# Turning a second layer's keys with DMA transposes, with one row per tile and two banks for the first maxima

## The edit

- A DMA transpose on the sync queue turns each half of a group of four tiles from `h_val` to `h_key`. The transposes on TensorE and the copies on ScalarE are gone. The maxima of the third phase's queries, the first to read `h_key`, wait for all 26.
- `h_val` loses its column of ones and is stored as two dense halves. The sums of weights of layer 1 now come from the sum of the averages' 128 columns divided by 128 (the rows carry a constant 1 added to a row of mean zero).
- ScalarE scales ten rows in nine tiles at even distance, to tile 50; before it scaled four in three tiles. The fp16 split of a group follows its last row.
- The maxima of the first phase alternate between two PSUM banks, and their plan and that of the statistics is laid anew; GpSimd takes fewer of the low halves (27 in place of 36), VectorE the rest.

```diff
-        h_val = sb("h_val", [128, NT, VW], F16)
+        h_val = sb("h_val", [128, 2, NT, D], F16)
-        P0_LOW = [t for t in range(4, 49) if t not in (9, 10, 11, 18, 19, 20, 30, 31, 32)]
-        COL_AT = (8, 17, 29)
+        P0_LOW = [t for t in range(4, 49) if t not in (9, 10, 11, 19, 20, 21, 33, 34, 35) and t % 4 != 2]
+        COL_AT = (8, 18, 32)
...
-            if ph == 0 and 6 <= i < 46:
-                n = [2 if m > 9 and m % 3 == 0 else 1 for m in range(6, 46)]
+            if ph == 0 and 6 <= i < 43:
+                n = [2 if m > 11 and m % 2 == 0 and m < 41 else 1 for m in range(6, 43)]
...
+        def row_at(t):
+            return 5 + t * 9 // 10
+        def split_at(g):
+            return row_at(span(g)[0] + span(g)[1] - 1) + 1
...
+            sp.wait_ge(sem("k_lo"), NG)
+            for g in range(NG + 1):
+                t0, n = span(g)
+                sp.wait_ge(sem("prep_split"), g + 1)
+                for half in range(2):
+                    sp.dma_start(h_key[:, half, t0:t0 + n, :], h_val[:, half, t0:t0 + n, :].rearrange("p t d -> p (t d)"),
+                                 transpose=True).then_inc(sem("h_turned"), 16)
...
-            def prep_out(g):
-                act.wait_ge(sem("ht_ps"), g + 1)
-                nc.scalar.copy(h_key[:, :, t0:t0 + n, :].rearrange("p s t d -> p s (t d)"),
-                               b7[:, :].bitcast(F16).rearrange("p (s w) -> p s w", s=2)[:, :, 0:n * D]).then_inc(sem("ht_out"), 1)
...
+                if ph < 2:
+                    inv = V.reciprocal(inv.unsqueeze(3), sums[:, :, :, D:D + 1])
+                else:
+                    link(V.reduce_sum(inv, sums[:, :, :, 0:D], axis=AX.X))
+                    link(V.tensor_scalar(small[:, 16:20], small[:, 16:20], 1.0 / D, None, ALU.mult))
+                    inv = V.reciprocal(small[:, 16:20], small[:, 16:20])
...
-                two = ph > 0
-                if c >= 1 + two:
-                    pe.wait_ge(sem("mx"), c - 1 if two else c)
-                bank, n = (bk[c % 2] if two else b6), 512 if g < NG else TAILW
+                if c >= 2:
+                    pe.wait_ge(sem("mx"), c - 1)
+                bank, n = bk[c % 2], 512 if g < NG else TAILW
...
-            def turn_h(g):
-                for half, c0 in ((0, C_F), (1, C_L)):
-                    for j in range(n):
-                        o = half * 512 + j * D
-                        last = T.transpose(b7[:, :].bitcast(F16)[:, o:o + D], h_val[:, g * GRP + j, c0:c0 + D], ident16[:, :])
-                last.then_inc(sem("ht_ps"), 1)
...
-                        pe.wait_ge(sem("ht_out"), NG + 1)
+                        pe.wait_ge(sem("h_turned"), 32 * (NG + 1))
```

More of the change, by code:

```diff
@@ L116, in build @@
         rt = gt[:, :, :].rearrange("p a b -> p (a b)")[:, 0:8 * QT * NE].rearrange("p (i t e) -> p i t e", i=8, t=QT)
-        v_f = h_val[:, :, :].rearrange("p t v -> p (t v)")[:, 0:2 * NT * D].bitcast(F32).rearrange("p (t d) -> p t d", t=NT)
+        v_f = h_val[:, :, :, :].rearrange("p s t d -> p (s t d)").bitcast(F32).rearrange("p (t d) -> p t d", t=NT)
         k_f = h_key[:, :, :, :].rearrange("p s t d -> p (s t d)").bitcast(F32).rearrange("p (t d) -> p t d", t=NT)
@@ L164, in build @@
                 (19, 21, cwx[:, :, :])],
-               [(0, 12, h_val[:, :, :].rearrange("p t v -> p (t v)")[:, 0:24 * QH].bitcast(F32).rearrange(
+               [(0, 12, h_val[:, :, :, :].rearrange("p s t d -> p (s t d)")[:, 0:24 * QH].bitcast(F32).rearrange(
                    "p (t q) -> p t q", t=12)),
@@ L188, in build @@
         MX0, MXN = 24, 3
-        P0_LOW = [t for t in range(4, 49) if t not in (9, 10, 11, 18, 19, 20, 30, 31, 32)]
-        ACT_ROWS = list(range(NG + 1))
-        COL_AT = (8, 17, 29)
+        P0_LOW = [t for t in range(4, 49) if t not in (9, 10, 11, 19, 20, 21, 33, 34, 35) and t % 4 != 2]
+        COL_AT = (8, 18, 32)
         CW = 3
@@ L217, in mx_plan @@
         def mx_plan(ph, i):
-            if ph == 0 and 6 <= i < 46:
-                n = [2 if m > 9 and m % 3 == 0 else 1 for m in range(6, 46)]
+            if ph == 0 and 6 <= i < 43:
+                n = [2 if m > 11 and m % 2 == 0 and m < 41 else 1 for m in range(6, 43)]
                 k = sum(n[:i - 6])
-                return k, [((k + m) % (NG + 1), (k + m) // (NG + 1)) for m in range(n[i - 6])]
+                return k, [((k + m) % (2 * NG + 2) // 2, (k + m) // (2 * NG + 2) * 2 + (k + m) % 2) for m in range(n[i - 6])]
             if ph in (1, 2) and i >= MX0:
@@ L244, in span, with split_due @@
             return g * GRP, min(GRP, NT - g * GRP)
+        def row_at(t):
+            return 5 + t * 9 // 10
+        def split_at(g):
+            return row_at(span(g)[0] + span(g)[1] - 1) + 1
         def rows_due(i):
[L248 to L252, removed]
+            return [t for t in range(NT) if row_at(t) == i]
+        def split_due(i):
+            return [g for g in range(NG + 1) if split_at(g) == i]
         def stats_due(i):
-            n = [1 + (m % 2 if m < 8 else m < 15 if m < 17 else m % 4 == 0) for m in range(29)]
+            n = [1 + (m % 2 if m < 8 else m % 5 in (0, 2, 4) if m < 18 else m == 18) for m in range(32)]
             t0 = 8 + sum(n[:i])
@@ L373, in _ @@
                                         ALU.subtract).then_inc(sem("k_lo"), 1)
-            pool.wait_ge(sem("v_lo"), NG - 1)
-            nc.gpsimd.memset(h_val[:, :, C_ONE:C_ONE + 1], SPLIT).then_inc(sem("h_one"), 1)
             inv_root(1)
@@ L397, in prep_low @@
                 pool.wait_ge(sem("h_hi"), g + 1)
-                nc.gpsimd.tensor_tensor(h_val[:, t0:t0 + n, C_L:C_L + D], ctx_nat[:, t0:t0 + n, :],
-                                        h_val[:, t0:t0 + n, C_F:C_F + D], ALU.subtract).then_inc(sem("prep_split"), 1)
+                nc.gpsimd.tensor_tensor(h_val[:, 1, t0:t0 + n, :], ctx_nat[:, t0:t0 + n, :], h_val[:, 0, t0:t0 + n, :],
+                                        ALU.subtract).then_inc(sem("prep_split"), 1)
             def low_p(c):
@@ L406, in _ @@
             column(0)
-            for t in range(4, 51):
+            for t in range(4, 53):
                 if t in P0_LOW:
@@ L411, in _ @@
                     column(COL_AT.index(t) + 1)
-                if t % 3 == 2 and 0 <= t // 3 - 3 <= NG:
-                    prep_low(t // 3 - 3)
+                for g in split_due(t - 1):
+                    prep_low(g)
             pool.wait_ge(sem("prep_split"), NG + 1)
@@ L594, in prep_rows @@
                         act.wait_ge(sem("k_cols"), sum(t // GRP >= hi for _, hi in GROUPS) + 1)
[L595 to L598, removed]
+                    row = nc.scalar.activation(ctx_nat[:, t, :], ctx_nat[:, t, :], ACT.Identity, scale=ck[:, 3, t:t + 1],
+                                               bias=ck[:, 4, t:t + 1])
+                    if t % GRP == GRP - 1 or t == FULL:
+                        row.then_inc(sem("act_rows"), 1)
             def prep_split(g):
[L602 to L607, removed]
-                if g == 0:
-                    act.wait_ge(sem("h_one"), 1)
-                nc.scalar.copy(h_val[:, t0:t0 + n, C_F:C_F + D], ctx_nat[:, t0:t0 + n, :]).then_inc(sem("h_hi"), 1)
-            def prep_out(g):
-                t0, n = g * GRP, min(GRP, NT - g * GRP)
-                act.wait_ge(sem("ht_ps"), g + 1)
-                if g == 0:
-                    act.wait_ge(sem("k_lo"), NG)
-                nc.scalar.copy(h_key[:, :, t0:t0 + n, :].rearrange("p s t d -> p s (t d)"),
-                               b7[:, :].bitcast(F16).rearrange("p (s w) -> p s w", s=2)[:, :, 0:n * D]).then_inc(sem("ht_out"), 1)
+                t0, n = span(g)
+                act.wait_ge(sem("act_rows"), g + 1)
+                if g == 0:
+                    act.wait_ge(sem("v_lo"), NG - 1)
+                nc.scalar.copy(h_val[:, 0, t0:t0 + n, :], ctx_nat[:, t0:t0 + n, :]).then_inc(sem("h_hi"), 1)
             def w_high(k):
@@ L629, in main @@
                 for i in range(NT):
+                    c = NT * ph + i
                     exps(ph, i)
@@ L633, in main @@
                             query0(1, i // 2 - 1)
[L634 to L640, removed]
+                        for g in split_due(i):
+                            prep_split(g)
+                        prep_rows(rows_due(i))
+                        if i == 46:
                             shift(1)
                     elif ph < 3:
+                        for g in split_due(c):
+                            prep_split(g)
                         mid(ph - 1, i)
@@ L819, in max_g @@
                 V.reduce_max(mx[:, j, g:g + 1], bank[:, 0:n], axis=AX.X).then_inc(sem("mx"), 1)
[L821 to L829, removed]
             def w_low(k):
@@ L840, in averages @@
                 dve.wait_ge(sem("pv_done"), NT * (ph + 1))
-                inv = V.reciprocal(small[:, 16:20].rearrange("p (b k) -> p b k", b=2).unsqueeze(3),
```

(49 more changed lines are left out.)

## The computation

```python
# layer 0: attention over the raw context, then a gated FFN
x = x + tanh(g_xattn[0]) * L0_attention(x, ctx)
x = x + tanh(g_ffn[0]) * L0_ffn(x)
# layer 1: attention over the normalised context, masked
a = (ctx - mean(ctx)) / sqrt(var(ctx) + 1e-5)      # per row of 128
scores = q @ k(a).T / sqrt(128); scores[mask == 0] = -1e9
x = x + tanh(g_xattn[1]) * layernorm(softmax(scores) @ v(a))
x = x + tanh(g_ffn[1]) * moe(x)                    # 32 routed, 16 anchor, 1 shared
```

## Where the time went without the edit

| What | Value |
|---|---|
| Median of 3 runs | 537.81 us |
| Profiled execution, its time | 542.96 us |
| Profiled execution, its span | 541.2 us |
| PE busy over the span | 492.1 us (91%) |
| DVE, ACT, POOL busy | 387.3, 374.6, 218.5 us |
| From 100 to 110 us: PE, DVE, ACT, POOL busy | 9.72, 8.08, 10.00, 6.34 us |
| From 170 to 180 us: the same | 10.00, 7.44, 7.25, 1.38 us |
| `h_key` copy on ACT (L618), 60 to 160 us | 12 of 1,044 ns |
| Transposes on PE (L1312), 60 to 160 us | 96, 7.3 us busy, 3.6 us idle ahead of them |
| DVE waiting for PE ahead of the maxima (L819), 60 to 160 us | 24.5 us in 35 waits |

### Its profile

How to read it: one execution, slowest core, us unless ns; L and a number is a source line. 1 busy time by engine, 2 the same in 40 slices (tenths; PEclk the granted TensorE clock), 3 DMA queues, 4 the chain that set the end, 5 groups by cost and what they waited for, 6 DMA issues and landing times.

```text
span 541.2 us, 11717 instructions
## 1 busy us (share of the span) xinstructions
PE 492.1 (91%) x4680; PEld 326.3 (60%) x4680; DVE 387.3 (72%) x855; ACT 374.6 (69%) x680; POOL 218.5 (40%) x208
## 2 busy tenths in 40 slices
PE   4979999898989999999999999998999997779996
PEld 2646666565656676556666655566667754346664
DVE  4598568774566565996679699768855576997774
ACT  3553589998967785546899856778889945345553
POOL 3898477786761013550100355102000034346554
PEclk9899999998999999999999999999999997999999
DMA  8410000000009000000300000000059400029800
GB/s 293 95 14 1 2 1 1 1 3 0 2 0 188 15 1 0 1 1 2 101 2 1 1 2 2 1 2 1 2 113 215 94 0 2 0 58 207 176 2 21
DMA packets 20679, 21.97 MB, mean 41 GB/s; under 512 B 7980, under 2 KB 13584, under 8 KB 20368
## 3 DMA queue, kind: packets, MB, share of 16 engines
q1 hardware_dynamic: 20192, 20.82, 16.9%
q10 hardware_dynamic: 432, 0.39, 0.3%
HBM read 20.43 MB, written 0.79 MB: 39 GB/s over the span
## 4 chain that ended last, share of the span: by engine, by line
PE 68%; DVE 18%; ACT 5%; POOL 4%; issue 3%; DMA 1%; SPq 0%; POOLq 0%; ACTq 0%; DVEq 0%
PE acc L1298 7%; PE acc L1299 7%; PE acc L1300 7%; PE bk L1232 6%; PE sco L1267 6%; PE sco L1268 6%; PE sco L1269 6%; DVE mx L770 3%; DVE mx L819 3%; DVE p_lo L815 2%; ACT p_hi L587 2%; PE sco L1198 2%; PE sco L1444 2%; PE sco L1445 2%; PE sco L1446 2%
## 5 line engine op out<-in xcount | busy, mean ns | idle before, releaser
L815 DVE TENSOR_TENSOR p_lo<-p_f,p_hi 128x512 f16<-128x512 f32 x132 | 89.2, 691 | 50.6 <-ACT p_f L588 50.2
L819 DVE TENSOR_REDUCE mx<-bk 128x1 f32<-128x512 f32 (+1 forms) x156 | 98.5, 666 | 34.6 <-PE bk L1232 34.2
L403 POOL TENSOR_TENSOR p_lo<-p_f,p_hi 128x512 f16<-128x512 f32 x72 | 83.7, 1165 | 79.1 <-ACT p_f L588 79.1
L436 POOL TENSOR_TENSOR p_lo<-p_f,p_hi 128x512 f16<-128x512 f32 x42 | 48.9, 1164 | 106.4 <-ACT p_hi L663 106.4
L587 ACT ACTIVATE p_hi<-sco,ck 128x512 f16<-128x512 f32 (+1 forms) x102 | 70.8, 694 | 28.1 <-PE sco L1269 25.4
L587 ACT ACTIVATE p_hi<-sco 128x512 f16<-128x512 f32 (+1 forms) x102 | 63.2, 619 | 29.7 <-PE sco L1269 28.5
L1298 PE MATMUL acc<-h_val,p_hi 128*128 128x129 f16 (+1 forms) x408 | 74.5, 220 | 6.9 <-DVE p_lo L815 5.4
L1298 PE MATMUL acc<-c_val,p_hi 128*128 128x129 f16 (+1 forms) x408 | 75.1, 220 | 3.4 <-DVE p_lo L815 1.3
L1299 PE MATMUL acc<-c_val,p_hi 128*128 128x128 f16 (+1 forms) x408 | 75.0, 221 | 0.0
L1300 PE MATMUL acc<-c_val,p_lo 128*128 128x129 f16 (+1 forms) x408 | 74.9, 220 | 0.0
L1299 PE MATMUL acc<-h_val,p_hi 128*128 128x128 f16 (+1 forms) x408 | 74.4, 220 | 0.0
(11 more groups left out here) (278 smaller groups left out, 1282.6 us busy)
## 6 DMA issues: line engine op xcount, KB each, us to landing
ctx_nat<-in_ctx_dram SPq DMA_DIRECT2D x2, 1024.0 KB, 9.2
ctx_nat<-cw_rows SPq DMA_DIRECT2D x2, 1024.0 KB, 13.5
h_val<-cw_rows SPq DMA_DIRECT2D x2, 1024.0 KB, 14.2
ctx_nat<-cw_rows SPq DMA_DIRECT2D x2, 512.0 KB, 6.1
c_val<-cw_rows SPq DMA_DIRECT2D x2, 512.0 KB, 18.2
h_val<-cw_rows SPq DMA_DIRECT2D x2, 512.0 KB, 6.3
h_key<-cw_rows SPq DMA_DIRECT2D x2, 512.0 KB, 19.0
c_val<-cw_rows SPq DMA_DIRECT2D x4, 192.0 KB, 17.5
```

The lines of the kernel that those rows point to most:

```text
L403: nc.gpsimd.tensor_tensor(p_lo[:, c % GRP, :], p_f[:, c % GRP, :], p_hi[:, c % GRP, :], ALU.subtract).then_inc(sem("p_low_pool"), 1)
L436: nc.gpsimd.tensor_tensor(p_lo[:, s, :], p_f[:, s, :], p_hi[:, s, :], ALU.subtract).then_inc(sem("hid_lo"), 1)
L815: V.tensor_tensor(p_lo[0:n, s, :], p_f[0:n, s, :], p_hi[0:n, s, :], ALU.subtract).then_inc(sem("p_low"), 1)
L819: V.reduce_max(mx[:, j, g:g + 1], bank[:, 0:n], axis=AX.X).then_inc(sem("mx"), 1)
```

## A guess before measuring

ScalarE was taken to bound the first phase before, TensorE after. A gain of 11.8 us, less 2, 1.4 and 1.4 us, plus some tenths, was put at about 7.5 to 8.5 us net: 529.5 us, range 525.5 to 534.5.

## Timing with the edit

Run time went down by 1.3%.

The changed kernel takes 530.39 us, the median of 4 runs (529.58 to 535.92), against 537.57 us for the kernel before (4 runs, 536.43 to 538.96). The ratio is 0.9867 with a 95% interval of 0.9826 to 0.9907: 7.2 us, or 1.3%, faster.

What follows compares the result with a forecast made beforehand.

Steps and rivals of the forecast that it cites:

- ScalarE set the pace of the first phase: First phase, before the change: ScalarE has no gap between its instructions and sets the pace, 5.84 us per three tiles.
- the 0.91 us that the prediction had for the copy: First phase: ScalarE's key copy takes 0.91 us in each period of three tiles, from 99.60 to 100.51.
- The pace before was 1.95 us a tile: First phase, before the change: one period of three tiles takes 5.84 us, or 1.95 us a tile.
- TensorE would be the longest after it, at 1.64 us a tile: First phase, after the change: TensorE's score, maximum and quarter-size products sum to 1.64 us a tile, longer than ScalarE's work.
- put at 1.53 us a tile: First phase, after the change: ScalarE needs 0.96 + 2.05 / 3.6 = 1.53 us a tile.
- The second bank hides the reduction that TensorE waited for: First phase: a second bank hides the 0.70 us reduction that the next maximum product waited for.
- The first phase would gain 8.4 us: First phase: 11.8 us gained, less 2 us for nearly level engines and 1.4 us for rows on seven last tiles.
- Row sums cost 0.7 us at each of two ends, 1.4 us in all: Ends of third and fourth phases: a reduction and two small operations delay the averages, about 0.7 us visible each, 1.4 us.
- The DMA transposes would fit: Sync queue, about 80 to 195 us: 26 transposes of 128 KB may take 4.4 us each and are expected to fit.
- the slower outcome: Transposes at 6 us each end near 236 us, stall TensorE some 40 us; kernel about 570 us; chance of slower 0.09.
- 11.8 - 2 - 1.4 - 1.4: Whole kernel: 0.31 us on about 38 tiles, less nearly level engines, rows on seven last tiles, and row sums.
- the saved column: Products, without the column of ones: one column fewer is worth some tenths of a us.

## Afterwards

### Why the prediction came near, and where it missed

The main cause of the gain is that the second layer's keys no longer pass through TensorE and ScalarE in the first phase. With the DMA transposes, the dense values and the row sums that these need alone, one bank and the old plans kept, the kernel took 534.10 us against 540.47 us for the kernel before on the same chip, ratio 0.9887, which is 6.1 of the 7.2 us; its first phase went from 104.7 to 96.5 us.

- **ScalarE set the pace of the first phase: it did, but TensorE was nearly level with it.** Most periods of three tiles took 5.82 us before. With TensorE's transposes cut to an eighth and the copies kept, they took 5.83 us, the first phase was only 1.1 us shorter, and ScalarE was busy for 10.00 of 10 us in its stretches. With the copies gone and TensorE's transposes kept, they took 5.60 us, the first phase was 2.7 us shorter, and ScalarE waited 8.1 us for those transposes at the place of the copy, for TensorE had only gaps of 0.3 us left. With both gone and the old plans kept, they took 4.92 us, 0.90 us less than before, which is the 0.91 us that the prediction had for the copy, and the first phase was 8.2 us shorter.
- **The pace before was 1.95 us a tile: too low.** It was read from one undisturbed period of three tiles, and most periods are like it (5.82 us). Over tiles 20 to 40 the starts of the exponentials give 2.18, for tiles 20, 32 and 35 took 1.3 to 1.5 us more than their like. A part of that is a wait of 1.98 us of TensorE for a low half that GpSimd made late, at about 122 us, after which TensorE's granted clock was 0.64 from 124 to 126 us and 0.51 from 126 to 128 us. The change took this wait of TensorE away as well, though with the DMA transposes alone tile 32 took as long as before (4.10 and 4.03 us), while ScalarE waited 2.2 us for GpSimd's scale columns.
- **TensorE would be the longest after it, at 1.64 us a tile: this step failed.** The pace is 1.79 us, and VectorE sets it. The prediction put rates only to ScalarE and TensorE, while the new plan gives VectorE nine more subtractions, and those that fall on one of GpSimd's take up to 1.68 us in place of 0.69. With the maxima's reductions cut from 674 to 287 ns, the pace became 1.64 us, the very floor that the prediction had summed, and the first phase 5.1 us shorter. (ScalarE, put at 1.53 us a tile, was busy for 9.70 and 9.82 of 10 us in that kernel, so it was nearly level too.)
- **The second bank hides the reduction that TensorE waited for: only with the new plan.** With the old plan it brought nothing: the pace was 1.88 us with either, and the first phase, 1.7 us shorter in the trace, differed by 1.64 us ahead of tile 12, where TensorE's granted clock fell to 0.50 in one trace and not in the other, and by 0.02 us behind it. With the new one, going back to one bank cost 6.7 us in the first phase and nearly the whole gain (ratio 0.9982): the waits of TensorE's weight loads for the reductions rose from 3.4 to 17.2 us between 84 and 150 us.
- **The first phase would gain 8.4 us: it gained 11.1 us in the traces.** The two misses on the pace work against each other; the pace of before was worse than taken by 0.23 us a tile, that of after by 0.15. The clock fell once in the phase in either trace, at about 1.5 us each, so that is no part of it.
- **Row sums cost 0.7 us at each of two ends, 1.4 us in all: mis-sized.** It was 3.0 us in the traces, 2.0 in the fourth phase and 1.0 behind it. The sums delay the averages by 0.92 us. At the third phase's end this lengthened TensorE's wait from 0.78 to 1.70 us, and its granted clock fell to 0.50, half of its 2.4 GHz, for about 3 us. In four of the five kernels with the sums it fell there, and in the one with the DMA transposes alone it did not. Without the sums both costs were gone, 2.3 and 0.9 us.
- **The DMA transposes would fit: they did, with room.** Each of the 26 held the queue for 1.26 us and landed in 2.5; they could have taken 4.4. But the slower outcome was real: with 102 transposes of one tile each, one every 1.34 us, the keys came at about 217 us, TensorE stood for 14.7 us, and the kernel took 553.46 us against 539.33.

The gain in the first phase, 2.7 us larger than forecast, and the costs behind it, 1.6 us larger for the sums and 0.7 us in the second phase, nearly cancel. That is why 529.5 us came near the 530.39 us measured, and it is luck: the sum was better than its terms. Nor did the terms add up to it. 11.8 - 2 - 1.4 - 1.4 is 7.0 us, with some tenths for the saved column about 7.3 us or 530.5 us, while 529.5 us took 8.3 us off. The 0.7 us of the second phase arise in its first four tiles and are there with the DMA transposes alone as well (0.7 us); their cause stays open. And what the bank and the plan together add to the 6.1 us (1.1 us by the medians' ratios) is inside the intervals.

### What to carry to other kernels

Where two engines that hand work to each other are nearly level, take the work off both, since one end alone gave 1.1 or 2.7 us here where both gave 8.2. After moving work off two engines, sum up every engine's rate per tile anew, the one that took work over first, and count on one period of the pace only after comparing it with the mean over some twenty tiles. A delay of under 1 us ahead of a TensorE that waits can cost more than double, where the clock falls after the longer wait (0.92 us cost 2.3 here). And before a difference of 1 to 2 us between two traces is put down to the change, compare the granted clock, stretch by stretch.

### What the hardware showed

- A DMA transpose held the sync queue for about the same time at both sizes that were run: 1.26 us for 128 KB, 1.23 us for 32 KB (medians). Few large ones are the form to choose.
- TensorE's granted clock fell to half (1.2 of 2.4 GHz) after a wait of 1.70 us at the end of the third phase, though it had been busy for 2.00 of 2 us just before, and stayed at 1.00 after one of 0.78 us. In the kernel with the DMA transposes alone the wait in the same place was 1.70 us too, and the clock stayed at 1.00; so the same wait does not always tip it; in the three other kernels with the sums it fell as well. The Trainium skill's "TensorE: Matmul & The Clock Gate" (section "HAM oscillation — how this bites in real kernels") tells of the clock falling after waits between groups of matmuls, in a kernel whose waits were of some 3 to 5 us. The traces agree that it falls after such a wait and differ in the wait's length: 1.70 us was enough here four times in five.
- A subtraction of VectorE with two inputs in SBUF took 1.68 us in place of 0.69 when it started 0.03 us after one of GpSimd's that took 1.16, while reductions from PSUM kept their 0.6 to 0.7 us beside GpSimd.
